# Maximum pieces start one attention step earlier, output turns move ahead of the value products, and one reduction instead of two precedes a tile's products

**Profile.** How to read it: one execution, slowest core, us unless ns; L and a number is a source line. 1 busy time by engine, 2 the same in 40 slices (tenths; PEclk the granted TensorE clock), 3 DMA queues, 4 the chain that set the end, 5 groups by cost and what they waited for, 6 DMA issues and landing times.

```text
span 1208.5 us, 24536 instructions
## 1 busy us (share of the span) xinstructions
PE 999.8 (83%) x8420; PEld 583.0 (48%) x8488; DVE 822.0 (68%) x1933; ACT 588.2 (49%) x984; POOL 408.9 (34%) x594
## 2 busy tenths in 40 slices
PE   4865799988656999889988899889888899898892
PEld 1542233335532333357774333357774333287892
DVE  6335978765779787755778787753778787046774
ACT  1432065666320656755442556665442556755561
POOL 3330011225310114255531114255531353223771
PEclk8786899999868999999999999999999999989996
DMA  3503231143032000331250000331250010031422
GB/s 111 162 2 90 72 121 62 66 141 102 8 101 65 13 4 18 103 109 27 54 155 15 20 3 16 100 102 36 56 153 18 13 30 16 11 92 59 121 69 83
DMA packets 66142, 78.50 MB, mean 65 GB/s; under 512 B 12694, under 2 KB 47766, under 8 KB 65766
## 3 DMA queue, kind: packets, MB, share of 16 engines
q1 hardware_dynamic: 60134, 64.86, 18.8%
q0 software_dynamic: 5888, 12.07, 4.1%
HBM read 52.12 MB, written 27.92 MB: 66 GB/s over the span
## 4 chain that ended last, share of the span: by engine, by line
PE 47%; DVE 27%; issue 7%; ACT 7%; DVEq 4%; POOL 4%; DMA 3%; SPq 1%; POOLq 0%; ACTq 0%
DVE MXP L1448 9%; PE PS L816 9%; PE PS L799 7%; PE PS L741 6%; PE PS L861 5%; ACT WORK L1053 4%; PE PS L640 3%; PE PS L623 2%; PE PS L660 2%; PE PS L870 2%; PE PS L647 2%; DVE WORK L1709 1%; PE PS L668 1%; PE PS L744 1%; POOL out_rows L1185 1%
## 5 line engine op out<-in xcount | busy, mean ns | idle before, releaser
L1053 ACT ACTIVATE WORK<-PS 128x1024 f32<-128x1024 f32 (+3 forms) x384 | 292.1, 813 | 278.0 <-PE PS L799 277.1
L1448 DVE TENSOR_REDUCE MXP<-PS 128x1 f32<-128x512 f32 (+3 forms) x608 | 360.9, 656 | 57.9 <-PE PS L741 21.8
L1145 POOL TENSOR_SCALAR_AFFINE_SELECT WORK<-WORK 128x256 f32<-128x256 f32 (+1 forms) x384 | 189.2, 501 | 577.7 <-ACT WORK L1053 477.6
L741 PE MATMUL PS<-KS,QS 128*128 128x512 bf16 (+3 forms) x726 | 218.2, 339 | 44.2 <-DVE MXP L1448 30.5
L799 PE MATMUL PS<-QS,KS 128*128 128x512 bf16 (+3 forms) x742 | 174.5, 329 | 15.1 <-ACT WORK L1053 9.9
L816 PE MATMUL PS<-WORK,VS 128*9 128x512 f32 (+3 forms) x1536 | 161.3, 492 | 7.8 <-POOL WORK L1145 6.9
L741 PEld LDWEIGHTS PS<-KS,QS 128*128 128x128 bf16 x768 | 75.3, 99 | 187.5 <-DVE MXP L1448 143.2
L1185 POOL DMA_INDIRECT out_rows<-WORK,SCATTER x92 | 94.8, 1031 | 118.6 <-ACT WORK L1083 107.6
L799 PEld LDWEIGHTS PS<-QS,KS 128*128 128x128 bf16 x768 | 64.9, 98 | 91.5 <-ACT WORK L1053 45.9
L744 PE MATMUL PS<-CSTB 128*128 128x128 bf16 x512 | 102.3, 227 | 3.0 <-DVE MXP L1448 1.9
L1018 ACT COPY WORK<-PS 128x512 f32<-128x512 f32 x128 | 74.3, 589 | 49.1 <-PE PS L623 49.0
(11 more groups left out here) (218 smaller groups left out, 1386.0 us busy)
## 6 DMA issues: line engine op xcount, KB each, us to landing
q_parts<-PARTS SPq DMA_DIRECT2D x48, 128.0 KB, 2.3
QS<-q_parts SPq DMA_DIRECT2D x64, 96.0 KB
KS<-k_parts SPq DMA_DIRECT2D x64, 96.0 KB
QS<-q_parts SPq DMA_DIRECT2D x64, 64.0 KB
KS<-k_parts SPq DMA_DIRECT2D x64, 64.0 KB
k_parts<-PARTS SPq DMA_DIRECT2D x24, 128.0 KB, 2.5
KS<-out_rows SPq DMA_DIRECT2D x6, 512.0 KB, 6.0
XT<-in_x_cols SPq DMA_DIRECT2D x4, 512.0 KB, 3.6
```

The costliest lines, as they stand in the source:

```text
L741: last = nc.tensor.matmul(PS[:, bank, m * n:(m + 1) * n], QS[:, 2 * g + j // 2, tile(qt)], KS[:, 4 * g + j, k0:k0 + n], start=True, stop=n ...
L1053: nc.scalar.activation(probs[:, at % 2, 2 * pair:2 * pair + 2, 0:n], PS[:, 2 * pair:2 * pair + 2, 0:n], ACT.Exp, scale=SCALE).then_inc(exp ...
L1145: pool.affine_select(out=v, in_=v, compare_op=ALU.is_ge, fill=0.0, base=0, pattern=[[0, heads], [1, P]], channel_multiplier=-1).then_inc(d ...
L1448: nc.vector.tensor_reduce(MXP[:, slot, heads[0]:heads[0] + len(heads), qt], src, AX.X, ALU.max).then_inc(ring_read, 1)
```

**Starting point.**

- time, median of 3 runs: 1207.28 us (1205.43 to 1209.91)
- the profiled execution: its own time: 1210.21 us
- its span: 1208.5 us
- TensorE (PE) busy: 999.8 us, 83%
- VectorE (DVE) busy: 822.0 us, 68%
- ScalarE (ACT) busy: 588.2 us, 49%
- GpSimd (POOL) busy: 408.9 us, 34%
- TensorE waiting for the pieces' reductions (L741 <- L1448): 30.5 us in 95 waits
- one reduction of a piece (L1448), mean of 608: 656 ns
- mean granted TensorE clock: 0.928 of full speed

**Reference program.**

```python
x = layernorm(x + linear_attention(x))            # phi(q), phi(k) = elu + 1, causal sums
h = x + softmax_attention(rmsnorm(x, g1))         # rope, causal, softmax(q k^T / sqrt(8)) v, then wo
y = h + moe(rmsnorm(h, g2))                       # top 2 of 8; (silu(x wg) * (x wu)) wd
out = layernorm(x + y)
```

**Modification.**

`A_MAX` goes from 2 to 1 and `MAX_ATT_STEPS` from 28 to 29: attention's pieces begin in its second step and still end in the same one. In a step of attention the output turn, which stood behind all pieces and the value products, now stands behind the second score pair and the early pieces, and VectorE's normalisation of those outputs (`norm_outputs`) comes behind the early reductions instead of behind all of them. `E_EARLY` goes from 2 to 1: in an expert slot VectorE reduces one piece ahead of the tile's products instead of two. TensorE already placed only one piece between the gate and the up products.

```diff
--- before.py
+++ after.py
@@ -115,9 +115,9 @@
 
 A_JOBS = (32, 33, 34, 36, 38, 39, 40, 41, 44, 45, 46)
 A_EXP, A_MAX0, A_PHI = 42, 43, 43
-E_EARLY = 2
+E_EARLY = 1
 MAX_IN_EXPERTS = 50
-A_MAX, MAX_ATT_STEPS = 2, 28
+A_MAX, MAX_ATT_STEPS = 1, 29
 A_GAP, A_WEIGHTS = 1, 3
 A_SLOTS = tuple(range(26, 34))
 A_LAST = 4
@@ -164,18 +164,24 @@
     return PLAN.get(("experts", n), NOTHING)[1][E_EARLY:]
 
 
+def attend_early(n):
+
+    turn, pieces, _ = PLAN.get(("attend", n), NOTHING)
+    return 0 if turn is not None else (len(pieces) + 1) // 3
+
+
 def ring_plan():
 
 
     items = []
     for phase, n in [("experts", n) for n in range(SLOTS)] + [("attend", n) for n in range(A_JOBS[0])]:
         turn, pieces, _ = PLAN.get((phase, n), NOTHING)
-        early = E_EARLY if phase == "experts" else 0
+        early = E_EARLY if phase == "experts" else attend_early(n)
         items += [("piece", g, i) for g, i in pieces[:early]]
+        if phase == "attend" and n >= 2 and STEPS[(n - 2) % NS][3]:
+            items.append(("out", n))
         items += [("max", turn)] if turn is not None else []
         items += [("piece", g, i) for g, i in pieces[early:]]
-        if phase == "attend" and n >= 2 and STEPS[(n - 2) % NS][3]:
-            items.append(("out", n))
     return {item: i for i, item in enumerate(items)}
 
 
@@ -824,18 +830,17 @@
                         pe.wait_ge(max_loaded[at // NS], 32 * (b + 1))
                     turn, pieces, _ = PLAN.get(("attend", at), NOTHING)
                     scores(b, at, 0)
-
-                    early = 0 if turn is not None else (len(pieces) + 1) // 3
+                    early = attend_early(at)
                     late = 0 if turn is not None else early + (len(pieces) - early + 1) // 2
                     max_pieces(b, pieces[:early])
                     scores(b, at, 1)
+                    if finished_half(at - 2) is not None:
+                        turn_outputs(b, finished_half(at - 2), ("out", at) if ("out", at) in RING else None)
                     max_pieces(b, pieces[early:late])
                     if at:
                         values(b, at - 1)
                     turn_max(b, turn)
                     max_pieces(b, pieces[late:])
-                    if finished_half(at - 2) is not None:
-                        turn_outputs(b, finished_half(at - 2), ("out", at) if ("out", at) in RING else None)
                     if beside and at in A_JOBS:
                         project(b + 1, A_JOBS.index(at), False)
                 values(b, ATT - 1)
@@ -1458,9 +1463,11 @@
 
             def attend(b, beside):
                 for at in range(ATT):
-                    maxima(b, *PLAN.get(("attend", at), NOTHING))
+                    turn, pieces, finished = PLAN.get(("attend", at), NOTHING)
+                    maxima(b, None, pieces[:attend_early(at)], None)
                     if finished_half(at - 2) is not None:
                         norm_outputs(b, finished_half(at - 2), 0.0, ("out", at) if ("out", at) in RING else None)
+                    maxima(b, turn, pieces[attend_early(at):], finished)
                     if b and at == A_WEIGHTS:
                         soft_output(b - 1, L_WEIGHTS)
                     if beside:
```

**Outcome.** Change in run time: -1.2%.

The changed kernel took 1194.34 us (median of 4 runs, 1191.44 to 1195.43), the kernel before 1208.0 us beside it. The ratio is 0.9878, with a 95% interval of 0.9858 to 0.9899: 1.2% faster. The profiled execution took 1193.36 us.

A forecast was written before the change was run, and what follows sets the result against it. The prediction took TensorE to bound the kernel where the change acts in attention, with VectorE close behind. Attention's 6 us and the expert slots' 1 us made 7 us, giving 1200.5 us, between 1193 and 1207.

The forecast's parts named there:

- the sum: Whole kernel: 6 us from four attentions plus 1 us from the expert slots, 7 us faster.
- its largest term: Expert slots: VectorE's second reduction behind the hidden product frees the up matmuls sooner; 1 us, only two batches counting.
- wait for it only 0.19 us in one tile and 0.35 us in the next: Expert slots: the up matmuls' short wait for the hidden product, the ground for giving only 1 us.
- TensorE's order stays as it is: Expert slots: only VectorE's second reduction moves, behind the hidden product; TensorE's order is unchanged.
- 3.5 pieces fit the idle start: Attention's start: about 3.5 pieces move into TensorE's gap, taking 2.3 us of VectorE work from tight steps; 0.9 us won.
- ScalarE's copy is done by then: Attention's moved output turns: a late piece, score pairs and an early piece give the copy time; nothing counted.
- the strongest way to a slower kernel: Attention: TensorE stalls for ScalarE's copy at five turns in each attention, costing 12 us, about 1212 us; slower chance 0.08.
- the forecast's 6 us: Four attentions, 1.5 us each: 0.9 us from the idle start and about 0.6 us from waits on reductions.

**Why the range held, and why the sum was still put together wrongly.**

The change made the kernel 1.2% faster, 1208.0 to 1194.3 us; a repetition gave 0.9%, 1207.9 to 1196.6 us. The forecast was 1200.5 us and faster by 7 us, so direction and range held, but the gain was larger, 11 to 15 us by the ratios, and its largest term had been put at 1 us. The range, 1193 to 1207 us, held by 1.3 us only.

**The main cause is one reduction instead of two (`E_EARLY` = 1), above all ahead of a tile's hidden product.** With that constant alone the kernel took 1198.9 us, ratio 0.9938 (0.9914 to 0.9961), 7.5 us of gain; with it in the slots that hold a tile alone the gain was 5.2 us. The forecast gave it 1 us. This is the step that failed: the up products "wait for it only 0.19 us in one tile and 0.35 us in the next", and "TensorE's order stays as it is". The mechanism was right for the tiles and its size was not, as the first two points show; the third was missed.

- The bracketed idle time in a timeline row is not the price of a wait. Matmul ends are modelled, and a following matmul can overlap the end shown for the one before: the gate products at 911.51 us are shown until 912.39, and the piece behind them starts at 912.23. From start to start, the piece and the up products behind it stood 0.62 and 0.74 us apart in two tiles where the wait was shown as 0.18 and 0.35 us; without the wait they stand 0.25 and 0.04 us apart. From gate products to gate products a tile took 3.16, 3.07 and 3.69 us before and takes 2.99, 2.72 and 3.11 us now: 1.1 us for three tiles, where the brackets of the same tiles make 0.53.
- What is won in the tiles is kept, and added to, up to attention. From the SiLU of the tile ahead of the first pieces to attention's first exponential it takes 41.6 and 41.5 us with this constant alone, where it was 44.0 and 44.1: 2.3 and 2.6 us, about half in the tiles and half behind them, where the next slots and the rest of the pieces start earlier.
- The same constant also moves the turn of the first group's maxima one piece earlier. The forecast, by which TensorE's order stays as it is, did not see this at all. It was worth 3.6 us (ratio 0.9970, 0.9956 to 0.9983) when done alone, and the tiles' part alone 5.2 us (0.9957, 0.9941 to 0.9973); their sum of 8.8 us and the 7.5 us of both lie within each other's intervals. TensorE's waits for the maxima's transfer, 2.1 us in four starts of attention, are gone, its waits at the turn itself grew from 2.7 to 4.3 us, and the granted clock in the second attention's first 4 us was 0.85 to 1.00 in the four profiled executions with the earlier turn and 0.59 to 0.63 in the four without; its first two steps took 4.06 us with the earlier turn alone, and 4.83 before. The remaining 2.8 of the 3.6 us were not located.

A queue in which each instruction waits for the one ahead is what makes the wait: in the third `between` before, the hidden product of tile 20 had its SiLU started at 909.25 us and its up products ended at 910.44 us, and ran at 912.29 us, since the reduction ahead of it waited for a piece issued at 911.27 us. With one reduction ahead the distance is 0.95 us. The Trainium skill, page "PSUM — Partial Sum Buffer", section "Engine vs sequencer instructions", says that VectorE's queue is strictly first in, first out; the trace agrees, by these 3.04 us.

For the clock, the Trainium skill, page "TensorE: Matmul & The Clock Gate", section "HAM oscillation — how this bites in real kernels", tells of a kernel whose TensorE waits for transfers and then begins each burst at 1.2 GHz. The waits there are some 3 to 5 us, longer than here. The profiles agree as far as they go: the four executions with a wait of 1.3 to 1.6 us for the maxima's transfer ahead of the second attention are those with the low clock behind it, and in the 2 us up to its first exponential TensorE was busy for 0.63 to 0.70 us in them and for 1.85 to 2.00 us in the other four. That the wait is the cause was not isolated: in the 4 us ahead of the attention the mean clock was 0.81 to 0.85 in the former and 0.50 to 0.70 in the latter, so the clock had gone another way already before.

**Earlier pieces in attention: 6 us forecast, 1.7 us measured (ratio 0.9986, 0.9972 to 1.0000) for that part alone.** The four attentions' stretches to the 33rd step got 3.2 us shorter together in its profile. The claim was that 3.5 pieces fit the idle start, 0.9 us each time. They do not fit for nothing: the third step starts 0.65 us later (4.71 instead of 4.06 us after the first exponential). The largest single differences behind it lie where the groups of maxima end, which the forecast did not look at. The step that turns a group's maxima holds the pieces that follow it. With the old layout the third group's turn had six pieces behind it, and ScalarE waited 3.87 us for the next scores. In the timeline of the third attention before, L753 is the turn, L1448 are reductions, L1053 exponentials:

```profile
719.07 1.94 ACT L1053 ACTIVATE WORK<-PS 128x1024 f32<-128x1024 f32 x2 [0.55 <-PE PS L799]
...
720.38 0.28 PE L753 MATMUL PS<-CST,NMAX 128*32 128x128 f32 x1
...
722.18 3.74 DVE L1448 TENSOR_REDUCE MXP<-PS 128x4 f32<-128x512 f32 x7
...
722.93 0.34 PE L741 MATMUL PS<-KS,QS 128*128 128x384 bf16 x1 [1.02 <-DVE MXP L1448]
...
724.88 1.51 ACT L1053 ACTIVATE WORK<-PS 128x768 f32<-128x768 f32 x2 [3.87 <-PE PS L799]
```

In the changed kernel that step has three pieces, and the wait is 1.38 us:

```profile
707.49 1.94 ACT L1058 ACTIVATE WORK<-PS 128x1024 f32<-128x1024 f32 x2 [1.09 <-PE PS L805]
...
708.79 0.28 PE L759 MATMUL PS<-CST,NMAX 128*32 128x128 f32 x1
...
710.81 1.02 ACT L1058 ACTIVATE WORK<-PS 128x1024 f32<-128x1024 f32 x1 [1.38 <-PE PS L805]
...
711.30 0.34 PE L747 MATMUL PS<-KS,QS 128*128 128x384 bf16 x1 [0.53 <-DVE MXP L1453]
...
712.16 1.02 ACT L1058 ACTIVATE WORK<-PS 128x1024 f32<-128x1024 f32 x1 [0.33 <-PE PS L805]
```

The four steps around it, 19 to 22, hold 14 pieces in both kernels and take 12.53 us instead of 13.39. But the second group pays for it: its turn now has six pieces behind it where it had four, and steps 8 to 11, with 14 pieces in both as well, take 13.22 us with the earlier pieces alone, where they took 12.04. So 0.9 us are won at one group and 1.2 lost at the other, by the rounding that lays out the pieces; the net gain of 0.83 us in the third attention comes from the steps before, between and behind them (3 to 7, 12 to 18, 23 and 24), which hold four pieces fewer and take 1.8 us less, against the 0.65 us at the start.

**Moved output turns: nothing forecast, nothing measured alone (ratio 1.0001, 0.9987 to 1.0016).** The reason given, that ScalarE's copy is done by then, holds in the changed kernel: in the third attention's 26th step the copy ends 0.21 us before the turn starts. With the moved turns alone it holds less well: the turn there starts 0.15 us later behind the score pair than in the changed kernel. A stall of some 0.6 us at each of 20 turns, the strongest way to a slower kernel, did not happen. What was missed is that with the earlier pieces the turns do seem to pay, 0.64, 0.63 and 0.33 us in the first, third and fourth attention beyond what the earlier pieces alone give; the two were not run together without the one early reduction. So the attentions together gave about what was forecast, 6.95 us in the profiled execution (0.8 of it clock), but by a different route: that the forecast's 6 us is near this is luck.

**What to carry to other kernels.**

Price a wait inside a loop by the period of the loop, start to start of the same instruction, with and without it; the idle time in brackets beside a pipelined matmul gave half. Where an engine works through a list in order, look at what stands ahead of the instruction that others need, and when its input is made: a 0.69 us reduction cost 2 us of delay because its piece came late. A constant that splits a list may place something else as well, so list everything that stands between the two halves before costing it, and when work is spread by rounding, compare the resulting steps one by one.

**What the runs showed of the hardware.**

Executions of the same stage agree to 0.01 us where the clock is at its upper level (82.37 and 82.37 us for the stretch of the third attention in two executions of the changed kernel), and differ by microseconds where it falls. The kernel with one early reduction in the slots with a tile alone had 6 us in the middle of the third attention (716.3 to 722.3 us) with a mean granted clock of 0.79, and its stretch to the 33rd step took 85.47 us where 83.83 us was measured before, with attention's instructions in the same order. A single profile can thus hide or feign a gain of 1.6 us in a stage; the stage's steps have to be compared beside their clock.
